# Node stages of a two-layer graph network on one core: paired windows, host-laid indices, ScalarE clearing, a last stage in groups

**Profile.** One profiled execution on the slowest core, in us unless ns is written; L12 is line 12 of the kernel. 1 busy time (PEld: TensorE's weight loads), 2 busy tenths in 40 slices (PEclk: granted clock), 3 DMA queues, 4 the chain that ended last, 5 costly groups with the idle time before them and its releaser, 6 DMA issues. The chain is left out here.

```text
span 9388.1 us, 166017 instructions
## 1 busy us (share of the span) xinstructions
PE 8537.5 (91%) x52125; PEld 7847.4 (84%) x52126; DVE 6333.0 (67%) x7523; ACT 5621.9 (60%) x10160; POOL 6558.1 (70%) x6704
## 2 busy tenths in 40 slices
PE   6999999998879999999898878888888888999997
PEld 6999999888879999999888857777777777888886
DVE  4666666766766666667767666666666666777776
ACT  3666666555537666665555436666666666666664
POOL 3777777765637777777666447777777777777774
PEclk9999999999979999999999979899999999999998
DMA  3222222111112222221111122222222222222221
GB/s 61 48 49 48 49 47 50 42 39 36 39 29 50 47 48 49 47 50 44 40 38 37 31 70 57 57 56 54 57 57 57 57 57 57 55 55 57 57 57 50
DMA packets 404389, 466.17 MB, mean 50 GB/s; under 512 B 194789, under 2 KB 273209, under 8 KB 403942
## 3 DMA queue, kind: packets, MB, share of 16 engines
q0 software_dynamic: 212000, 156.07, 10.8%
q1 hardware_dynamic: 190388, 308.83, 10.5%
q10 hardware_dynamic: 1938, 0.49, 0.0%
HBM read 451.33 MB, written 13.55 MB: 50 GB/s over the span
## 5 line engine op out<-in xcount | busy, mean ns | idle before, releaser
L636 PE MATMUL banks<-split_sb,e_low_hot 128*128 128x400 f32 x20000 | 4283.2, 358 | 40.0 <-ACT e_low_hot L606 40.0
L636 PEld LDWEIGHTS banks<-split_sb,e_low_hot 128*128 128x128 f32 x20000 | 3796.7, 192 | 83.6 <-ACT e_low_hot L606 40.5
L855 POOL DMA_INDIRECT big<-hn_table,src_i x2875 | 2853.5, 993 | 884.8 <-issue 869.6
L606 ACT ACTIVATE e_low_hot<-e_key_off 128x1536 fp32r<-128x1536 f16 x1000 | 1272.2, 1272 | 1851.9 <-PE banks L639 1820.7
L581 POOL DMA_INDIRECT big<-p_table,src_i x1875 | 1807.6, 964 | 756.3 <-issue 556.2
L581 POOL DMA_INDIRECT big<-h_table,src_i x1875 | 1806.5, 963 | 727.7 <-issue 559.0
L688 DVE TENSOR_REDUCE picked<-banks 128x48 f32<-128x1200 f32 x1000 | 1194.2, 1194 | 1204.0 <-PE banks L639 1201.0
L602 ACT ACTIVATE e_key_off<-e_key_in,node_off 128x384 f16<-128x384 f16 (+1 forms) x4000 | 1920.8, 550 | 114.6 <-DMA e_hi_in<-sel_dram 32.8
L708 DVE SCALAR_TENSOR_TENSOR hot<-dst_f,win_base,banks 128x1536 bf16<-128x1536 f32 (+1 forms) x934 | 1762.5, 1896 | 310.3 <-issue 181.2
L890 PE MATMUL banks<-hn_split,e_low_hot 128*128 128x448 f32 x7000 | 1487.4, 369 | 73.5 <-issue 68.3
L890 PEld LDWEIGHTS banks<-hn_split,e_low_hot 128*128 128x128 f32 x7000 | 1298.7, 188 | 202.2 <-issue 61.8
(11 more groups left out here) (208 smaller groups left out, 5989.4 us busy)
## 6 DMA issues: line engine op xcount, KB each, us to landing
e_wide<-in_edge_t SPq DMA_DIRECT2D x125, 832.0 KB
e_key_in<-sel_dram SPq DMA_DIRECT2D x250, 320.0 KB
e_hi_in<-sel_dram SPq DMA_DIRECT2D x250, 320.0 KB
big<-hn_table,src_i POOLq DMA_INDIRECT x2875
big<-p_table,src_i POOLq DMA_INDIRECT x1875
big<-h_table,src_i POOLq DMA_INDIRECT x1875
e_key_in<-gate_dram SPq DMA_DIRECT2D x125, 64.0 KB
src_i<-in_src SPq DMA_DIRECT2D x375, 12.5 KB, 1.7
```

The source lines that it names most:

```text
L606: act.activation(low_hot[gr][:, :, :], off, ACT.Relu, bias=1.0, scale=-1.0).then_inc(low_made, 1)
L636: pe.matmul(o, low_hot[gr][:, h, e], split_sb[:, h:HI1 * HI2:HI2, part * H:(part + 1) * H], start=(h == 0 and part == 0), stop=False)
L855: pool.indirect_dma_start(buf[u][:, j, 0:F], None, table, bass.IndirectOffsetOnAxis(ap=src_i[u][:, j:j + 1], axis=0),).then_inc(gathered[u ...
```

**Timings so far.**

| What | us |
| --- | --- |
| median time | 9398.32 |
| profiled execution: own time | 9389.86 |
| profiled execution: span | 9388.1 |
| PE busy in the span | 8537.5 |
| stage a: first node product starts | 34.73 |
| stage a: last product group (4 pieces) starts | 87.11 |
| first gather of the first loop starts | 135.57 |
| first gather of the second loop starts | 2810.00 |
| first of the last stage's products starts | 9304.1 |

**Computes.**

```python
x = _layernorm(x + _L0_gnn_ref(x, edge_index, ...))
# L0: h = x @ W_lin + b_lin
#     h = tanh(mean_aggregate(h) @ W1_agg + h @ W1_root + b1)
#     out = tanh(mean_aggregate(h) @ W2_agg + h @ W2_root + b2)
x = _layernorm(x + _L1_gnn_ref(x, edge_attr_64, src, dst, ...))
# L1: h = x @ Wn.T + bn
#     w = ssp(ssp(edge_feats @ We1.T + be1) @ We2.T + be2)   # ssp = softplus - log 2
#     agg = segment_sum(h[src] * w, dst)
#     out = ssp(agg @ Wc.T + bc) @ Wp.T + bp
```

**Patch.** Stage a: the host lays `x` out so that a product takes two node columns (128 partitions) against a block-diagonal weight, and lays out the destination and source indices by partition; five loads that the first product needs have a semaphore of their own, the other loads move to another queue; the digits are computed ahead of the table; `acc` is cleared by ScalarE at the start, since `x` has a tile of its own. Stages b and c: ScalarE clears the columns of `acc` behind each tanh, in place of one memset by GpSimd. Stage d: softplus, projection and norm run in one loop over 14 groups of 7 columns; GpSimd subtracts the mean; softplus's offset goes into the last bias.

```diff
+NPAIR = NQ // 2
+XCUT = (0, 8, 24, 40, NPAIR)
+ACUT = (0, 24, NPAIR)
 BCUT = (0, 30, 60, 90, NQ)
...
+ND = NQ // DQ
+DN = DQ * F
 assert NB * EB == E and VN <= ACC and NPACK * CQ == NQ
...
+        x_pair = tiles.enter_context(nc.sbuf_tensor("x_pair", [P, NPAIR * P], F32))
+        x_w = x_pair[:, :]
+        a_out = banks[:, 0:NQ * 2 * H].rearrange("p (i w c) -> p w i c", w=2, c=2 * H)
+
+        def halves(t):
+            return t.rearrange("p (w i) c -> p w i c", w=2)
 
...
                 for k in range(4):
                     sp.dma_start(x_w[:, XCUT[k] * P:XCUT[k + 1] * P], xw[:, XCUT[k] * P:XCUT[k + 1] * P]
                                  ).then_inc(a_x_in[k], 16)
-                    if k == 0:
-                        sp.dma_start(dst_f[:, :, :].bitcast(I32), dst_v).then_inc(dst_in, 16)
-                sp.dma_start(sel_src, src.rearrange("(n p j) -> p n j", p=P, j=SLOTS)
-                             [:, :, SLOTS - SEL:]).then_inc(sel_src_in, 16)
+                    if k == 1:
+                        sp.dma_start(sel_src_i, src_sel).then_inc(sel_src_in, 16)
+                    if k == 2:
+                        sp.dma_start(dst_f[:, :, :].rearrange("p n j -> p (n j)").bitcast(I32), dst_all
+                                     ).then_inc(dst_in, 16)
+                for tile, dram in loads[FIRST:]:
+                    sp.dma_start(tile, dram).then_inc(weights_in, 16)
+                sp.wait_ge(iotas, 1)
+                for tile, dram in corners:
+                    sp.dma_start(tile, dram).then_inc(weights_in, 16)
                 for c in range(2):
                     sp.wait_ge(a_tab, c + 1)
-                    sp.dma_start(p1_v[:, ACUT[c]:ACUT[c + 1], :], tab[:, ACUT[c]:ACUT[c + 1], :]).then_inc(a_store, 16)
+                    for w in range(2):
+                        a, b = w * NPAIR + ACUT[c], w * NPAIR + ACUT[c + 1]
+                        sp.dma_start(p1_v[:, a:b, :], tab[:, a:b, :]).then_inc(a_store, 16)
...
-                pool.wait_ge(a_psum, 7)
-                pool.memset(acc[:, :], 0.0)
 
             @block.scalar
             def _(act):
-                for tile, dram in loads:
-                    act.dma_start(tile, dram).then_inc(weights_in, 16)
-
+                for tile, dram in loads[0:FIRST]:
+                    act.dma_start(tile, dram).then_inc(first_in, 16)
                 act.wait_ge(iotas, 1)
-                for tile, dram in corners:
-                    act.dma_start(tile, dram).then_inc(weights_in, 16)
+                act.copy(acc[:, :], zero_col[:, :].to_broadcast([F, ACC]))
 
                 for c in range(2):
-                    act.wait_ge(a_psum, (4, 7)[c])
-                    act.copy(p1_n[:, ACUT[c]:ACUT[c + 1], :], a_out[:, ACUT[c]:ACUT[c + 1], 0:H]).then_inc(a_p1, 1)
-                    act.copy(root[:, ACUT[c]:ACUT[c + 1], :], a_out[:, ACUT[c]:ACUT[c + 1], H:2 * H]).then_inc(a_root, 1)
+                    a, b = ACUT[c], ACUT[c + 1]
+                    act.wait_ge(a_psum, (3, 7)[c])
+                    act.copy(halves(p1_n[:, :, :])[:, :, a:b, :], a_out[:, :, a:b, 0:H]).then_inc(a_p1, 1)
+                    act.copy(halves(root[:, :, :])[:, :, a:b, :], a_out[:, :, a:b, H:2 * H]).then_inc(a_root, 1)
...
-                pe.wait_ge(weights_in, ALL_IN)
-                pe.matmul(bank[7][0:F, 0:2 * H], w_linT[:, :], w1_both[:, :], start=True, stop=True)
+                pe.wait_ge(first_in, 16 * FIRST)
+                for w in range(2):
+                    pe.matmul(bank[7][w * F:(w + 1) * F, 0:2 * H], w_linT[:, :], w1_both[:, :], start=True, stop=True)
                 pe.matmul(bank[7][0:1, 2 * H:4 * H], c_lin[:, :], w1_both[:, :], start=True,
                           stop=True).then_inc(a_w_psum, 1)
                 pe.wait_ge(a_w, 1)
                 for b in range(7):
-                    n = min(16, NQ - 16 * b)
-                    for k in range(4):
-                        if XCUT[k] < 16 * b + n and (b == 0 or XCUT[k] >= 16 * b - 1):
-                            pe.wait_ge(a_x_in[k], 16)
-                    pe.matmul(bank[b][:, 0:n * 2 * H], ones_row[:, :], bias_wide[:, 0:n, :], start=True, stop=False)
+                    n = min(8, NPAIR - 8 * b)
+                    if 8 * b in XCUT:
+                        pe.wait_ge(a_x_in[XCUT.index(8 * b)], 16)
+                    pe.matmul(bank[b][:, 0:n * 4 * H], ones_row[:, :], bias_wide[:, 0:2 * n, :], start=True, stop=False)
                     for i in range(n):
-                        q = 16 * b + i
-                        last = pe.matmul(bank[b][:, i * 2 * H:(i + 1) * 2 * H], x_w[:, q * P:(q + 1) * P],
-                                         w1_all[:, :], start=False, stop=(i == n - 1))
+                        k = 8 * b + i
+                        last = pe.matmul(bank[b][:, i * 4 * H:(i + 1) * 4 * H], x_w[:, k * P:(k + 1) * P],
+                                         w1_pair[:, :], start=False, stop=(i == n - 1))
                     last.then_inc(a_psum, 1)
 
+                pe.wait_ge(consts, 1)
+                pe.wait_ge(weights_in, ALL_IN)
                 pe.wait_ge(a_tab, 2)
...
@@ -408,68 +428,78 @@
                 dve.tensor_copy(win_base[:, :], win_base_i[:, :])
                 dve.tensor_copy(node_off[:, :], node_off_i[:, :])
                 dve.tensor_scalar(hi_key[:, :], node_off_i[:, 0:1], -1.0, None, ALU.mult)
-                dve.wait_ge(dst_in, 16)
-                dve.tensor_copy(dst_f[:, :, :], dst_f[:, :, :].bitcast(I32))
-                dve.drain()
-                dve.tensor_reduce(dst_ext[:, 0, :], dst_f[:, :, :], AX.X, ALU.min)
-                dve.tensor_reduce(dst_ext[:, 1, :], dst_f[:, :, :], AX.X, ALU.max).then_inc(small, 1)
-                dve.wait_ge(weights_in, ALL_IN)
+                dve.wait_ge(iotas, 2)
+                dve.wait_ge(a_w_psum, 1)
+                for w in range(2):
+                    dve.tensor_copy(w1_pair[w * F:(w + 1) * F, w * 2 * H:(w + 1) * 2 * H],
+                                    bank[7][w * F:(w + 1) * F, 0:2 * H])
+                dve.tensor_copy(bias_1[:, 0:H], bank[7][0:1, 2 * H:3 * H])
+                dve.tensor_tensor(bias_1[:, H:2 * H], bank[7][0:1, 3 * H:4 * H], r_b1[:, :], ALU.add)
+                dve.drain()
+                dve.tensor_copy(bias_wide[:, :, :], bias_1[:, :].unsqueeze(1).to_broadcast([1, 16, 2 * H])).then_inc(a_w, 1)
                 dve.wait_ge(consts, 1)
                 dve.tensor_copy(others[:, :, :], others_f)
                 dve.tensor_scalar(split_sb[:, NQ:, :].rearrange("p a c -> p (a c)"), others_f[:, 0:4, :]
                                   .rearrange("p a f -> p (a f)"), 0.0, None, ALU.mult)
-                dve.wait_ge(a_w_psum, 1)
-                dve.tensor_copy(w1_all[:, :], bank[7][0:F, 0:2 * H])
-                dve.tensor_copy(bias_1[:, 0:H], bank[7][0:1, 2 * H:3 * H])
-                dve.tensor_tensor(bias_1[:, H:2 * H], bank[7][0:1, 3 * H:4 * H], r_b1[:, :], ALU.add)
-                dve.drain()
-                dve.tensor_copy(bias_wide[:, :, :], bias_1[:, :].unsqueeze(1).to_broadcast([1, 16, 2 * H])).then_inc(a_w, 1)
+                dve.wait_ge(sel_src_in, 16)
...
+                dve.drain()
+                dve.sem_inc(sel_digits, 1)
+
+
+                for c in range(2):
+                    if c == 1:
+                        dve.wait_ge(dst_in, 16)
+                        dve.tensor_copy(dst_f[:, :, :], dst_f[:, :, :].bitcast(I32))
+                        dve.drain()
+                        dve.tensor_reduce(dst_ext[:, 0, :], dst_f[:, :, :], AX.X, ALU.min)
+                        dve.tensor_reduce(dst_ext[:, 1, :], dst_f[:, :, :], AX.X, ALU.max).then_inc(small, 1)
+                    a, b = ACUT[c], ACUT[c + 1]
+                    dve.wait_ge(a_p1, c + 1)
+                    table_rows(dve, halves(p1_n[:, :, :])[:, :, a:b, :], halves(tab[:, :, :])[:, :, a:b, :],
+                               halves(split_sb[:, 0:NQ, :])[:, :, a:b, :],
+                               top[:, 0:2 * (b - a), :].rearrange("p (w i) h -> p w i h", w=2),
+                               low[:, 0:2 * (b - a), :].rearrange("p (w i) h -> p w i h", w=2), a_tab)
+
+                dve.wait_ge(weights_in, ALL_IN)
...
+                dve.tensor_scalar(bc_wide[:, :], ones_blk[:, :], bc_off[0:F, :], None, ALU.mult)
...
+                dve.tensor_tensor(bp_all[:, :], bp_all[:, :], bank[6][:, F:2 * F], ALU.add)
...
+        def clear(act, a, b):
+            act.copy(acc[:, 0:VN].rearrange("f (p q) -> f p q", q=NQ)[:, :, a:b],
+                     zero_col[:, :].unsqueeze(2).to_broadcast([F, P, b - a]))
+
...
                     act.wait_ge(b_pre, c + 1)
                     h = root[:, BCUT[c]:BCUT[c + 1], :]
                     act.activation(h, h, ACT.Tanh).then_inc(b_h, 1)
+                    clear(act, BCUT[c], BCUT[c + 1])
...
-                pool.wait_ge(b_psum, NBC)
-                pool.memset(acc[:, :], 0.0)
...
```

(189 more changed lines are left out.)

17 lines of the change are left out of this document (6 added, 11 removed).

**Predicted.** The unedited edge loops fill most of the span, so savings come from the node stages, where time saved is saved outright: 58, 9.5, 7.5 and 15 us, in all 90 us off, giving 9308 us, range 9286 to 9334 us.

**Effect.** Run time went down by 1.2%.

The changed kernel takes 9285.19 us (median of four runs, 9284.88 to 9288.19 us) against 9397.56 us before (four runs, 9395.35 to 9399.93 us): 112.4 us less, a ratio of 0.9882 with a 95% interval of 0.9871 to 0.9894. The profiled executions are 9388.1 and 9281.8 us long, 106.3 us apart; the execution of before that was profiled was 7.7 us faster than its median. Executions of one kernel differ by several microseconds, mostly in the loops, so what follows goes by lengths of stages inside a trace.

A forecast was written before the change was run, and what follows sets the result against it.

The forecast's parts named there:

- I take 58 us off stage a.: Stage a: products start near 11 us and end near 50, transposes begin near 57 instead of 117.26; 58 us less.
- A step is bound by PE at some 3.5 to 4 us: Stage d, interleaved: PE bounds each step, 14 steps with filling and draining take about 69 us, 15 us less.
- if GpSimd's subtraction stands in VectorE's way: Stage d: a way for less than the 90 us to come off; no size given.
- This gives back about 9.5 and 7.5 us: Stages b and c: VectorE instructions standing 10.38 and 8.73 us during GpSimd's memset shrink once ScalarE clears.
- The loops were to stay as they are.: Three edge loops: not edited, they fill most of the span, given as 9,170 us; the saving lies in the node stages.
- a lower clock in the loops: Loops: granted clock falls from 0.951, loops grow 1.1%, time about 9410 us; strongest way to slower, slower having chance 0.02.

**Why the prediction was right in direction and too small in its sum.**

The main cause: the stage ahead of the first loop is a chain that all engines must end before the loop starts, and the change shortened it by 64.5 us, from 135.6 to 71.0 us. With that stage's changes alone the kernel took 9325.6 us, 0.9931 of the time before (0.9915 to 0.9948). Undoing one thing at a time in the changed kernel, in one run each, shows what the 64.5 us are made of: one product for each column instead of pairs puts 20.1 us back, the digits behind the table 13.8 us, all loads under one semaphore 12.3 us. If the parts add up, 18.3 us are left, which were not run alone. The two traces place some 17 of them. The copy of the weight product stood 7.5 us behind the destination's cast and minima on VectorE (24.35 to 31.85 us), and now starts at once. The second half of the table took 14.4 us, because its first cast stood 10.23 us beside GpSimd's memset; it takes 6.2 us, with a cast of 0.58 us. And the last weight lands 1.8 us earlier even with all loads under one semaphore.

The prediction of 9308 us came from four terms, 58, 9.5, 7.5 and 15 us, in all 90 us. The traces give 64.5, 10.4, 8.4 and 25.2 us, in all 108.5 us, and the loops took 2.2 us back. The direction held in all four and the mechanism in three; in the last stage VectorE set the pace, where the prediction had TensorE. The measured 9285.19 us lies 0.8 us under the lower end of the range given, 9286 to 9334 us.

- **"I take 58 us off stage a."** The forecast had a start near 11 us, products that end near 50 us and transposes from 57 us on. The start was right if the bias product ahead of the first group is meant (11.33 us). The products ended at 46.3 us. That much the trace before already gave: its rows of 32 pieces take 7.0 us and the bias product between them 2.0 us, so six groups with half the pieces and a short one come to some 34 us, with an end near 45 us. The transposes began at 52.7 us. The transposes' forecast stood for 60 us, of which 58 were taken. The work behind the transposes was not touched, 18.3 and 18.4 us to the first gather. The step was right and too small by 6.5 us.
- **"A step is bound by PE at some 3.5 to 4 us", hence 69 us for the last stage.** This step was wrong in size and in the engine. The size: one fourteenth of the stage's 48.8 us of product time is 3.5 us, but products that follow each other overlap in the records. In the changed kernel the two kinds of product are busy for 27.3 and 24.8 us, 52.1 us in all, while TensorE is busy for 42.99 us. From start to start a projection takes 1.47 us and a softplus product at most 1.65 us, so a step is 3.12 us and the stage 58.8 us. The engine: VectorE's instructions fill the 3.12 us without idle time, and the weight load of each projection waits for VectorE's softplus. The last projection has no softplus product before it, and still starts 3.11 us behind the one ahead of it, after 1.21 us of waiting for the softplus. With the subtraction of the mean put back on VectorE the step is 3.59 us and the stage 64.0 us. How much shorter a step TensorE alone would allow, no run shows.
- **Less comes off "if GpSimd's subtraction stands in VectorE's way".** This came true in part, though more came off in all: the scaling of the variance takes 0.44 us beside it and 0.17 us without it, 0.27 us of each step. The subtraction's move is still worth 5.2 us of the stage. The interleaving is the larger part of the gain: in two halves, all else kept, the stage takes 75.1 us, so interleaving gives 16.3 of the 25.2 us.
- **"This gives back about 9.5 and 7.5 us"** in the two middle stages, where ScalarE clears in place of GpSimd: 10.4 and 8.4 us in the traces. With the memsets put back the stages are 9.9 and 8.1 us longer. That VectorE stood because of GpSimd's memset is shown by the stalled instructions, which end within 0.3 us of it each time. The Trainium skill, "SBUF — State Buffer", section "Who interferes with whom", says that VectorE's cast and tensor_scalar can take ports that they share with GpSimd, and that one of the two then waits for the other's whole instruction, while tensor_reduce never does. The traces agree: beside GpSimd's memsets of 10.61 us a cast took 10.38 us and a tensor_scalar 8.74 us, a tensor_reduce 0.61 us.
- **The loops were to stay as they are.** They did, within 2.2 us in all. Their length was given as 9,170 us, which counted the two middle stages in; the loops alone are 8956 us. The way to a slower time, a lower clock in the loops, did not come about: the mean granted clock is 0.951 before and 0.952 after.

**What to carry to other kernels.**

Where loops are fenced by stages that all engines must end, look at each stage as a chain and move off it whatever does not need its data: loads that the first product doesn't read, index arithmetic, clearing. Read the price of a row of products from the start of one to the start of the next, not from the sum of their durations. An engine that the profile shows as busy throughout need not set the pace: look at what the first instruction of each step waits for. Two passes of which each leaves idle the engine that the other works hardest are worth interleaving even where every engine seems half busy.

**What the runs showed of the hardware that was not expected.**

The granted clock of TensorE is at the lower of its two levels (0.50, which is 1.2 GHz) in all of stage b and most of stage d, although the profile shows the engine busy without a gap for 20 us and more of each. The windows of the changed kernel show it around the start of stage b (window and length, PE, weight loads, DVE, ACT, POOL, granted clock, DMA share, GB/s):

```profile
2640.00:2670.00 30.00, 23.57 (x171) 22.11 (x169) 22.71 (x24) 2.01 (x4) 0.00 (x0) 0.99 0.00 1
2670.00:2680.00 10.00, 7.92 (x46) 7.45 (x46) 4.77 (x5) 0.00 (x0) 1.40 (x1) 0.50 0.00 0
2680.00:2700.00 20.00, 20.00 (x84) 20.00 (x84) 1.85 (x4) 3.91 (x2) 1.17 (x2) 0.50 0.00 1
```

Before the clock fell, the loop's products ran with 23.57 of 30.00 us busy; stage b's products have 64 rows and 17 columns each. It is much the same in the kernel before (0.52 over its stage b; 0.54 and 0.57 in the two halves of its stage d, against 0.53 over stage d now), so it explains nothing of the gain; what these stages would take at the higher level was not tried.

A float32 piece of 64 columns costs hardly more than one of 32: 16 pieces took 3.67 us with pairs, 32 pieces of half the columns 7.04 us, both at a granted clock of 1.00. And ScalarE clears the 64 by 12,627 tile in 10.71 us, about as long as GpSimd's 10.61 us, but nothing on VectorE waits for it.
